# Re-ordering the hand-over from the routing stage to the expert stage of a two-FFN kernel

## The chip, the cores and the metric

One core of a Trainium2 chip. The metric is the device time of one execution in microseconds (us); less is better. TensorE (PE), VectorE (DVE), ScalarE (ACT), GpSimd (POOL) and SyncE (SP) each run their own instruction list in order and meet through semaphores.

## The reference

Three residual steps on x of shape 2 x 2048 x 256 in fp32: half an FFN block, a causal attention, and half of the same FFN block again. The FFN block, for each of the 4096 tokens:

```python
xln = ln1(x); x = x + (sigmoid(xln @ Wr) * (xln @ Wv)) @ Wo; state = xln @ Ws
h = ln2(x)
bids = conf * capital_shares * difficulty + h @ W_aff      # three experts
w = argmax(bids)
out_e = square(relu(h @ K[e])) @ V[e]                      # experts 0, 1
out_2 = ((h @ W1) * sigmoid(state @ W2)) @ W3              # expert 2
y = x + out_w * conf_w / (conf_w + 1e-6)
```

Each token needs only the expert that won.

## The kernel before, in words

Every fp32 product is made of three matmuls on a high and a low part of each operand. So each operand is split: ACT writes the high part, and DVE or POOL writes the low part as a difference.

An FFN block has two stages, and both blocks run the same code.

The **group stage** (`ffn_a_*`) takes 8 groups (g = 0 to 7) of 512 tokens. After the first products (`Wo`, then `x2` adds them), DVE takes row statistics (`stats2`), POOL turns them into scales (`rs2`), ACT normalizes (`z2`), PE transposes (`T2`, two halves by column c), ACT and DVE split the result (`h_hi`, `h_lo`), PE multiplies it by the bid weights (`bids`), ACT copies (`bd`), PE transposes back (`bidT`), DVE sums (`bid_sum`), ACT takes the sigmoid (`conf`), DVE finds the winner (`gates`), PE counts (`prefix`), DVE makes scales and row numbers (`win`, `rank`). DVE's `residual` and POOL's `rowz` fill the rest of the rows, and POOL's `scatter` writes them to DRAM sorted by expert, four indirect DMAs a group.

The **slot stage** (`ffn_b_*`) takes 18 slots (j = 0 to 17) of 256 sorted rows, each with one expert. SP loads rows (`z_in`), POOL loads weight halves (`k_in`). For each slot PE transposes (`sT`), ACT and DVE split (`shi`, `slo`), PE multiplies in four quarters (`K(j,0)`, `K(j,1)`), ACT takes relu (`relu(j,n)`), DVE squares it into a buffer (`sq`), ACT writes the high part (`square`), and POOL the low part (`hrlo(j,n)`, L1663). The last quarter goes through `sigm` and `gated`. PE then multiplies by V (`V(j)`), DVE makes output rows (`orow`), and POOL sends them (`send`).

The first 5 groups settle what is in slots 0 to 7. So the slot stage starts while groups 5, 6 and 7 are still in routing, and their steps are written by hand between those of slots 0 to 6: in `ffn_b_tensor` (L672), `ffn_b_scalar` (L988), `ffn_b_vector` (L1440) and `ffn_b_gpsimd` (L1653). When group 7 has its row numbers, DVE works out slots 8 to 17 (`late_tiles`, `late_places`, `late_starts`, `late_regions`, `late_alone`, `late_numbers`); the last of these raises `flag`, for which slot 8's loads wait. They wait too for the `pads` that POOL writes.

The order of every engine is the order in the text; there is no planner. Tiles share space: the x rows of group 7 lie where slot 1's `hr1_hi` is written, and a wait in `square` guards that.

Of the kernel before, what the change touches and what calls it, by code (L numbers as in the profile page):

```python
# [2452 lines left out]
```

## Time and profile before

| | us |
|---|---|
| median of 3 runs | 1073.57 |
| range of the 3 | 1072.27 to 1075.91 |
| the profiled execution, its own time | 1073.57 |
| its span | 1071.9 |
| PE busy | 913.6 (85%) |
| DVE busy | 741.1 (69%) |
| ACT busy | 587.1 (55%) |
| POOL busy | 546.9 (51%) |

The span is that of the profiled execution, from its first to its last instruction; 1.7 us lie around it. Busy shares are averages over stages with different limits. Times in the rows are from the start of the span. The slot stage of the first FFN begins near 169 us, that of the second near 803 us.

### The profile page before, as it was taken

Reading aid. Unit: us, or ns where it says so; the run is one execution under the profiler, and the core shown is the slowest. Engines: PE = TensorE matmul, PEld = TensorE weight load, DVE = VectorE, ACT = ScalarE, POOL = GpSimd, SP = SyncE. Lnnn points to the kernel's source line nnn. Section 1 sums busy time; section 2 is a strip of 40 time slices with the busy share of each in tenths; the row PEclk is TensorE's granted clock in tenths of the full one; section 3 lists DMA queues with packets and bytes.
Section 4 is the critical chain, followed back from the end, with each engine's and each line's share of the span. In section 5 each row is a group of like instructions: output and inputs, shape, how many; then the busy total and the mean of one; then the engine's idle time right before and its main releaser. Section 6 shows DMA issues by size and latency. Waiting matters only on the chain.

```text
span 1071.9 us, 20295 instructions
## 1 busy us (share of the span) xinstructions
PE 913.6 (85%) x6490; PEld 840.8 (78%) x6490; DVE 741.1 (69%) x1871; ACT 587.1 (55%) x1279; POOL 546.9 (51%) x656
## 2 busy tenths in 40 slices
PE   7989766978799998788998899887877889899986
PEld 6877546978799888677987788766757779899986
DVE  4779986568766665266766667689986778766653
ACT  4767546553555554156554555676646645455552
POOL 3446665566566666470222001267666476566664
PEclk8988878898899999899999999999989989899999
DMA  7323236355555443220111122304255365555542
GB/s 253 119 103 134 119 131 221 116 157 199 167 177 154 147 136 123 74 72 11 60 58 42 40 74 64 100 21 172 87 190 177 102 195 198 156 156 158 158 133 66
DMA packets 72975, 134.58 MB, mean 126 GB/s; under 512 B 7422, under 2 KB 54398, under 8 KB 72704
## 3 DMA queue, kind: packets, MB, share of 16 engines
q0 software_dynamic: 19232, 73.75, 20.4%
q1 hardware_dynamic: 53632, 59.42, 17.8%
q8 instruction: 62, 1.02, 0.4%
q14 instruction: 49, 0.40, 0.1%
HBM read 89.81 MB, written 44.64 MB: 125 GB/s over the span
## 4 chain that ended last, share of the span: by engine, by line
DVE 19%; PE 17%; issue 9%; POOL 6%; ACT 5%; POOLq 2%; DMA 1%; SPq 0%; DVEq 0%; ACTq 0%
PE bank L431 8%; PE banks4to L1993 3%; PE banks4to L431 3%; DVE state_gate L1467 2%; DVE pT_lo L2283 2%; PE bank L2005 1%; POOL out_x L1670 1%; POOLq L1702 1%; POOL hr_lo L1663 1%; ACT p L2153 1%; DVE chunk_max L2273 1%; POOL attn_x L2381 1%; DVE relu_squared L1469 1%; DVE state_gate L1465 1%; ACT pT_hi L2162 1%
## 5 line engine op out<-in xcount | busy, mean ns | idle before, releaser
L1663 POOL TENSOR_TENSOR hr_lo<-relu_squared,hr_hi 128x512 fp32r<-128x512 f32 (+1 forms) x144 | 178.3, 1252 | 113.8 <-ACT hr_hi L1043 61.2
L431 PE MATMUL bank<-v_hi,hr_hi 128*128 x544 | 160.0, 294 | 26.7 <-POOL hr_lo L1663 23.3
L431 PE MATMUL bank<-v_hi,hr_lo 128*128 x544 | 156.7, 288 | 0.0
L431 PE MATMUL bank<-v_lo,hr_hi 128*128 x544 | 156.7, 288 | 0.0
L1455 DVE TENSOR_TENSOR relu_squared<-relu 128x512 f32<-128x512 f32 (+1 forms) x108 | 100.5, 934 | 57.1 <-ACT relu L1017 35.3
L431 PEld LDWEIGHTS bank<-v_hi,hr_hi 128*128 128x128 f32 x544 | 107.0, 197 | 31.4 <-issue 31.2
L1043 ACT CAST hr_hi<-relu_squared 128x512 fp32r<-128x512 f32 (+1 forms) x36 | 21.4, 596 | 194.1 <-DVE relu_squared L1469 194.1
L431 PEld LDWEIGHTS bank<-v_hi,hr_lo 128*128 128x128 f32 x544 | 106.9, 196 | 0.1
L431 PEld LDWEIGHTS bank<-v_lo,hr_hi 128*128 128x128 f32 x544 | 106.8, 196 | 0.0
L1446 DVE TENSOR_TENSOR slot_zT_lo<-banks4to,slot_zT_hi 128x512 fp32r<-128x512 f32 (+1 forms) x68 | 41.9, 655 | 86.8 <-ACT slot_zT_hi L999 83.4
L1599 POOL DMA_INDIRECT routed_rows<-out_rows,row_index x64 | 65.4, 1022 | 50.3 <-DVE row_index L1199 35.0
L1017 ACT ACTIVATE relu<-bank,slot_k_bias,slot_relu 128x256 f32<-128x256 f32 (+1 forms) x144 | 71.3, 545 | 25.1 <-PE bank L431 18.1
L431 PE MATMUL bank<-slot_zT_hi,kx_hi 128*128 128x256 f32 (+1 forms) x288 | 82.7, 287 | 1.3 <-DMA kx_lo<-first_product_halves 1.2
L1561 POOL TENSOR_SCALAR rsqrt_work<-mean_var 128x4 f32<-128x4 f32 x16 | 5.5, 343 | 150.1 <-DVE mean_var L1114 149.9
L431 PE MATMUL bank<-slot_zT_hi,kx_lo 128*128 128x256 f32 (+1 forms) x288 | 81.9, 284 | 0.0
L431 PE MATMUL bank<-slot_zT_lo,kx_hi 128*128 128x256 f32 (+1 forms) x288 | 81.7, 284 | 0.0
L2153 ACT ACTIVATE p<-banks4to,minus_row_max 128x512 f32<-128x512 f32 (+2 forms) x80 | 49.8, 629 | 35.8 <-DVE minus_row_max L2276 27.9
L1030 ACT ACTIVATE hr_hi<-relu 128x512 fp32r<-128x512 f32 (+1 forms) x108 | 66.1, 612 | 4.1 <-issue 1.8
L2162 ACT CAST pT_hi<-bank 128x512 fp32r<-128x512 f32 (+1 forms) x72 | 39.2, 565 | 41.3 <-PE bank L2005 40.8
L431 PE MATMUL bank<-zT_hi,w_hi 128*128 128x512 f32 x96 | 43.7, 455 | 21.0 <-DVE r_gate L1336 18.2
L2283 DVE TENSOR_TENSOR pT_lo<-bank,pT_hi 128x512 fp32r<-128x512 f32 (+1 forms) x72 | 47.0, 658 | 19.5 <-ACT pT_hi L2162 19.0
L431 PEld LDWEIGHTS bank<-slot_zT_hi,kx_hi 128*128 128x128 f32 x288 | 55.5, 193 | 1.9 <-DMA kx_lo<-first_product_halves 1.9
(334 smaller groups left out, 3145.6 us busy)
## 6 DMA issues: line engine op xcount, KB each, us to landing
kx_hi<-first_product_halves POOLq DMA_DIRECT2D x36, 512.0 KB
kx_lo<-first_product_halves POOLq DMA_DIRECT2D x36, 512.0 KB
slot_z<-routed_rows SPq DMA_DIRECT2D x60, 256.0 KB
slot_row<-routed_rows SPq DMA_DIRECT2D x30, 258.0 KB
attn_x<-x_after_ffn SPq DMA_DIRECT2D x16, 256.0 KB, 3.0
attn_out<-x_after_ffn SPq DMA_DIRECT2D x16, 256.0 KB, 2.7
x_after_attention<-attn_out SPq DMA_DIRECT2D x16, 256.0 KB, 2.1
x_rows<-x_after_attention SPq DMA_DIRECT2D x8, 512.0 KB, 4.3
```

The costliest lines, as they stand in the source:

```text
L431: mm = pe.matmul(outv, w(pw), m(pm), start=(n_first and k == 0), stop=(n_last and k == 2))
L1017: last = act.activation(b.r[n % 2][:, h, 0:m], raw, ACT.Relu, bias=b.kb[:, j, at:at + 1], scale=b.fl[:, j:j + 1])
L1030: act.activation(b.hr[j % 2][0][:, 2 * q:2 * q + 2, 0:m], b.r[n % 2][:, :, 0:m], ACT.Square).then_inc(f["hrhi"], 1)
L1446: dve.tensor_tensor(b.sh[j % 2][1][:, part, :, 0:n], slot_bank(b, j, part).rearrange("p (c n) -> p c n", c=CC)[:, :, 0:n], b.sh[j % 2][0][ ...
L1455: dve.tensor_tensor(b.sq[n % 2][:, :, 0:width(j)], one, one, ALU.mult).then_inc(f["sq"], 1)
L1467: r.link(dve.scalar_tensor_tensor(gate, one, b.fl[:, j:j + 1], gate, ALU.mult, ALU.max))
L1599: pool.indirect_dma_start(routed, bass.IndirectOffsetOnAxis(b.posi[g % 2][:, t:t + 1].bitcast(U32), 0), b.rows[g % 2][:, t, :], None).then ...
L1663: pool.tensor_tensor(b.hr[j % 2][1][:, 2 * q:2 * q + 2, 0:m], b.sq[n % 2][:, :, 0:m], b.hr[j % 2][0][:, 2 * q:2 * q + 2, 0:m].bitcast(F32) ...
L1993: mm = pe.matmul(out[:, at:at + n], b.kq[pw][:, q, 0, t * P:(t + 1) * P], part, start=(k == 0 and i == 0 and not last), stop=(k == 2), ski ...
L2153: act.activation(b.p[s % 2][t][:, c * KEYS:c * KEYS + w], bank(("S", s, t, c))[:, 0:w], ACT.Exp, bias=b.nbias[:, s % 2, t:t + 1], accum_ou ...
L2162: act.copy(b.pT[m % 2][0][:, 0:w], b.bank(m % 2)[:, 0:w]).then_inc(a["pthi"], 1)
L2283: dve.tensor_tensor(b.pT[m % 2][1][:, 0:w], b.bank(m % 2)[:, 0:w], b.pT[m % 2][0][:, 0:w].bitcast(F32), ALU.subtract).then_inc(a["ptlo"], 1)
```

## The change

It moves steps within the four hand-written orders, and changes some of the waits and addresses that go with them. No step is added or taken out.

- **Addresses.** The x buffers 2 and 3 change places, so group 7's rows lie under quarters 0 and 1 of slot 1's `hr1_hi`, no longer under quarters 2 and 3. Both halves of the last two groups' T2 go to bank 5 (second halves: bank 0 before).
- **PE.** `prefix(5)` moves ahead of `K(0,1)`. T2 of groups 6 and 7 is cut in two: the first half ahead of `K(1,0)` or `K(3,0)`, the second behind it. `bids(6)` moves behind `sT(2)`, `prefix(6)` ahead of `V(1)`. V(0) no longer waits for group 6's h_lo, nor V(2) for group 7's.
- **ACT.** `h_hi` is cut in two: for group 6 the halves are in slots 0 and 1, for group 7 at the end of slot 2 and in slot 3. `z2(7)` moves ahead of `square(1,0)`, `relu(1,1)` ahead of both, `conf(6)` into slot 2, `bd(6)` behind `gated(1)`. The wait of slot 1's `square` for `residual(7)` and `rowz(7)` moves from quarter 2 to quarter 0.
- **DVE.** `rank(5)` moves ahead of `sq(0,1)`, `stats2(7)` behind `slo(1,1)`, `residual(7)` behind `sq(1,1)`. `h_lo(6)` is cut: one half behind `sq(1,0)`, the other behind `gated(1)`. `bid_sum(6)`, `gates(6)`, `win(6)` are placed in slot 2. `late_regions` moves from slot 5 to slot 6, `late_numbers` from ahead of `slo(7)` to behind `orow(5)`.
- **POOL.** `scatter(5)` moves from behind `hrlo(0,3)` to ahead of `rs2(7)` and `hrlo(0,2)`; `k_in(2)` moves behind `hrlo(0,3)`, and `rowz(7)` ahead of `hrlo(1,0)`.

```diff
 def turned_bank(b, g, c):
-    return b.bank({NG - 1: (5, 0), NG - 2: (7, 0)}.get(g, (0, 1))[c])
+    return b.bank({NG - 1: (5, 5), NG - 2: (7, 5)}.get(g, (0, 1))[c])
...
 def ffn_b_tensor(pe, b, f, s):
     slot.K(0, 0)
+    r.prefix(last - 2)
     slot.K(0, 1)
     slot.sT(1, 0)
     slot.sT(1, 1)
-    r.prefix(last - 2)
+    r.T2(last - 1, (0,))
     slot.K(1, 0)
-    r.T2(last - 1)
+    r.T2(last - 1, (1,))
     slot.K(1, 1)
-    r.bids(last - 1)
     slot.sT(2, 0)
     slot.sT(2, 1)
+    r.bids(last - 1)
     slot.V(0)
     r.bidT(last - 1)
...
+    r.prefix(last - 1)
     slot.V(1)
-    r.prefix(last - 1)
+    r.T2(last, (0,))
     slot.K(3, 0)
-    r.T2(last)
+    r.T2(last, (1,))
...
 def square(j, n):
-        if n == 2 and j == 1:
+        if n == 0 and j == 1:
             act.wait_ge(f["res"], NG)
             act.wait_ge(f["rowz"], NG)
...
 def ffn_b_scalar(act, b, f, s):
     relu(0, 3)
+    r.h_hi(last - 1, (0,))
     gated(0)
     relu(1, 0)
+    relu(1, 1)
+    r.z2(last, range(GT))
     square(1, 0)
-    relu(1, 1)
     square(1, 1)
-    r.h_hi(last - 1)
+    r.h_hi(last - 1, (1,))
     relu(1, 2)
     sigm(1)
+    square(1, 2)
     relu(1, 3)
     shi(2, 0)
     shi(2, 1)
+    gated(1)
     r.bd(last - 1)
-    r.conf(last - 1)
-    r.z2(last, range(GT))
-    square(1, 2)
-    gated(1)
...
 def ffn_b_vector(dve, b, f, r, s):
     sq(1, 0)
-    r.h_lo(last - 1)
+    r.h_lo(last - 1, (0,))
     sq(1, 1)
+    r.residual(last)
     slo(2, 0)
     slo(2, 1)
     sq(1, 2)
-    r.bid_sum(last - 1)
     gated(1)
-    r.residual(last)
+    r.h_lo(last - 1, (1,))
     orow(0)
-    r.gates(last - 1)
...
         elif j == 6:
+            r.late_regions()
             r.late_alone()
-            r.late_numbers()
...
         elif j == 5:
             r.late_starts()
-            r.late_regions()
+        elif j == 6:
+            r.late_numbers()
...
 def ffn_b_gpsimd(pool, b, f, dst, tail, s=None):
     hrlo(0, 0)
+    hrlo(0, 1)
+    tail.scatter(last - 2)
     tail.rs2(last)
-    hrlo(0, 1)
-    tail.k_in(2)
     hrlo(0, 2)
     hrlo(0, 3)
-    tail.scatter(last - 2)
-    hrlo(1, 0)
-    hrlo(1, 1)
+    tail.k_in(2)
     tail.rowz(last)
-    hrlo(1, 2)
-    hrlo(1, 3)
+    for n in range(4):
+        hrlo(1, n)
```

## Rows read from the trace of the kernel before

**Rows 1.** Busy time by stretch (start:end, length, then each engine's busy us).
```profile
168.97:197.93 28.96, 24.34 (x181) 23.54 (x180) 16.70 (x48) 17.54 (x37) 17.57 (x20) 0.88 0.42 143
197.93:233.46 35.53, 29.59 (x230) 28.40 (x229) 25.58 (x56) 20.25 (x42) 21.20 (x20) 0.95 0.47 142
233.46:298.26 64.80, 54.83 (x420) 54.30 (x420) 51.27 (x142) 30.11 (x64) 40.50 (x40) 0.89 0.57 190
803.09:830.68 27.59, 21.70 (x181) 21.17 (x180) 18.36 (x53) 17.98 (x38) 17.17 (x20) 1.00 0.53 179
830.68:866.38 35.70, 29.51 (x230) 28.27 (x228) 26.55 (x56) 20.24 (x42) 21.34 (x20) 0.95 0.47 141
```

**Rows 2.** Timeline of POOL, the last hrlo of two late slots (start, us, instruction, idle before).
```profile
302.03 1.29 POOL L1663 TENSOR_TENSOR hr_lo<-relu_squared,hr_hi 128x512 fp32r<-128x512 f32 x1 [2.00 <-ACT hr_hi L1043]
...
315.49 1.29 POOL L1663 TENSOR_TENSOR hr_lo<-relu_squared,hr_hi 128x512 fp32r<-128x512 f32 x1 [2.00 <-ACT hr_hi L1043]
```

**Rows 3.** Timeline of PE, four of its waits in the stretch that is re-ordered.
```profile
187.40 0.79 PE L518 MATMUL banks4to<-hT_hi,w_bid 128*128 128x512 f32 x1 [3.44 <-DVE hT_lo L1139]
...
219.29 0.63 PE L507 MATMUL banks4to<-ident_sb,out_rows 128*128 128x128 f32 x4 [4.28 <-DVE row_index L1199]
...
283.84 0.58 PE L431 MATMUL bank<-slot_zT_hi,k_hi 128*128 128x256 f32 x1 [5.52 <-DVE slot_zT_lo L1446]
...
822.71 0.50 PE L518 MATMUL banks4to<-hT_hi,w_bid 128*128 128x512 f32 x1 [3.46 <-DVE hT_lo L1139]
```

**Rows 4.** Timeline of DVE, sq(0,0) of the first and of the second FFN.
```profile
171.90 0.68 DVE L1455 TENSOR_TENSOR relu_squared<-relu 128x512 f32<-128x512 f32 x1
...
807.27 0.68 DVE L1455 TENSOR_TENSOR relu_squared<-relu 128x512 f32<-128x512 f32 x1
```

**Rows 5.** Timeline of POOL, the steps that change places in slots 0 and 1.
```profile
174.40 0.20 POOL L1575 TENSOR_SCALAR rsqrt_work<-mean_var 128x4 f32<-128x4 f32 x1 [0.39 <-DVE mean_var L1360]
...
176.25 1.27 POOL L1663 TENSOR_TENSOR hr_lo<-relu_squared,hr_hi 128x512 fp32r<-128x512 f32 x1
...
178.35 0.79 POOL L1622 DMA_DIRECT2D kx_lo<-first_product_halves  x1
...
183.93 1.32 POOL L1599 DMA_INDIRECT routed_rows<-out_rows,row_index  x1 [0.18 <-issue]
...
188.12 0.97 POOL L1599 DMA_INDIRECT routed_rows<-out_rows,row_index  x1 [0.30 <-DVE relu_squared L1455]
...
191.62 2.63 POOL L1589 TENSOR_SCALAR out_rows<-x_rows,rsqrt_work 128x256 f32<-128x256 f32 x4
```

**Rows 6.** Timeline of ACT in slot 2, from relu(2,2) to shi(3,1).
```profile
207.35 1.02 ACT L1017 ACTIVATE relu<-bank,slot_k_bias,slot_relu 128x256 f32<-128x256 f32 x2 [1.30 <-DVE relu_squared L1455]
...
210.21 1.10 ACT L999 CAST slot_zT_hi<-banks4to 128x512 fp32r<-128x512 f32 x2
```

**Rows 7.** Timeline of DVE, single steps beside different work of POOL.
```profile
186.05 0.69 DVE L1139 TENSOR_TENSOR hT_lo<-banks4to,hT_hi 128x512 fp32r<-128x512 f32 x1 [1.75 <-ACT hT_hi L865]
...
202.64 1.15 DVE L1160 TENSOR_TENSOR expert_bids<-expert_bids,conf_rows 128x12 f32<-128x12 f32 x1
...
216.11 1.63 DVE L1467 SCALAR_TENSOR_TENSOR state_gate<-relu,slot_relu,state_gate 128x512 f32<-128x512 f32 x1
...
229.51 0.75 DVE L1467 SCALAR_TENSOR_TENSOR state_gate<-relu,slot_relu,state_gate 128x512 f32<-128x512 f32 x1
```

**Rows 8.** PE alone by stretch, V(3) and V(4): length, busy, granted clock, DMA.
```profile
245.00:254.00 9.00, 8.96 (x53) 0.67 0.16 53
260.00:266.00 6.00, 6.00 (x53) 1.00 0.56 217
```

**Rows 9.** Timelines of POOL, DVE and SP where slot 8 becomes known.
```profile
282.24 0.97 POOL L1606 DMA_INDIRECT routed_rows<-pad_rows,pad_row_index  x1 [0.31 <-issue]
...
282.77 0.16 DVE L1226 CAST slot_numbers<-slot_first_tile 128x11 int32<-128x11 f32 x1
...
287.53 0.94 SPq L1727 DMA_DIRECT2D slot_z<-routed_rows  x2
```

More of the change, by code:

```diff
@@ L122, in at @@
             return nc.alloc_sbuf_tensor_at(name, [P, *shape], dt, offset=base + 4 * word)
-        b.x = [at(f"x_rows{i}", w, [GT, C]) for i, w in enumerate((0, 1024, 4608, 5632, 23056))]
+        b.x = [at(f"x_rows{i}", w, [GT, C]) for i, w in enumerate((0, 1024, 5632, 4608, 23056))]
         b.bd = at("bids_columns", 2048, [GROUP])
@@ L495, in T2 @@
                 else:
-                    pe.wait_ge(f["orow"], 2)
+                    pe.wait_ge(f["hlo"], 2 * g + 1)
             elif g == NG - 2:
@@ L500, in T2 @@
                 else:
-                    pe.wait_ge(f["slo"], 3)
+                    pe.wait_ge(f["posr"], g)
             elif c == 0 and g + 4 <= NG:
@@ L810, in V @@
         if j == 0:
-            pe.wait_ge(f["hlo"], 2 * (NG - 1))
+            pe.wait_ge(f["slo"], 3)
             if s:
@@ L815, in V @@
             pe.wait_ge(f["orow"], j)
-            if j == 2:
-                pe.wait_ge(f["hlo"], 2 * NG)
         row = pe.value_load(b.slots[0:1, 2, j:j + 1], min_val=0, max_val=CC + HC)
@@ L1008, in relu @@
             act.wait_ge(f["flag"], 1)
-        if j == 2 and n == 0:
-            act.wait_ge(f["hrhi"], 4 * j - 1)
+        if j == 1 and n >= 2:
+            act.wait_ge(f["hrhi"], 4 * j + n - 1)
         if 4 * j + n >= 2:
@@ L1077, in ffn_b_scalar @@
         square(j, 0)
-        if j == 4:
+        if j == 2:
+            r.conf(last - 1)
+        elif j == 3:
+            r.h_hi(last, (1,))
+        elif j == 4:
             r.conf(last)
@@ L1081, in ffn_b_scalar @@
         square(j, 1)
-        if j == 3:
-            r.h_hi(last)
         relu(j, 2)
@@ L1091, in ffn_b_scalar @@
         gated(j)
-        if j == 3:
+        if j == 2:
+            r.h_hi(last, (0,))
+        elif j == 3:
             r.bd(last)
@@ L1488, in ffn_b_vector @@
     sq(0, 0)
-    r.stats2(last)
     r.win(last - 2)
+    r.rank(last - 2)
     sq(0, 1)
@@ L1493, in ffn_b_vector @@
     slo(1, 1)
-    r.rank(last - 2)
+    r.stats2(last)
     sq(0, 2)
@@ L1502, in ffn_b_vector @@
     sq(1, 2)
-    r.bid_sum(last - 1)
     gated(1)
-    r.residual(last)
+    r.h_lo(last - 1, (1,))
     orow(0)
-    r.gates(last - 1)
     for j in range(2, NSLOT):
         sq(j, 0)
-        if j == 3:
-            r.h_lo(last)
+        if j == 2:
+            r.bid_sum(last - 1)
+        elif j == 3:
+            r.h_lo(last, (1,))
         sq(j, 1)
-        if j == 4:
+        if j == 2:
+            r.gates(last - 1)
+        elif j == 4:
             r.gates(last)
@@ L1522, in ffn_b_vector @@
             slo(j + 1, 1)
-        if j == 2:
-            r.win(last - 1)
         sq(j, 2)
@@ L1527, in ffn_b_vector @@
         if j == 2:
+            r.win(last - 1)
             r.rank(last - 1)
@@ L1532, in ffn_b_vector @@
         orow(j - 1)
-        if j == 3:
+        if j == 2:
+            r.h_lo(last, (0,))
+        elif j == 3:
             r.bid_sum(last)
@@ L1659, in hrlo @@
         pool.wait_ge(f["sq"], 4 * j + n + 1)
-        if j < 2 and n == 2:
+        if j < 2 and n == 0:
             pool.wait_ge(f["res"], NG - 1 + j)
```

## The prediction

> **What bounds the kernel now.** I read the page first: TensorE is busy for 85% of the span, but that is a mean over stages, so I went on to the timeline of TensorE around the hand-over. There it stands still at four kinds of places: for h_lo(6) ahead of bids(6), for row numbers ahead of T2(7), for the winners ahead of prefix(7), and for slo(7), which sits on VectorE behind the late tables; three of them are in [rows 3]. I call the start of K(j,0) the clock of slot j. By the stretches in [rows 1], K(0,0) to K(2,0) takes 28.96 us, K(2,0) to K(4,0) 35.53, K(4,0) to K(8,0) 64.80; in the second FFN the first two are 27.59 and 35.70. Then I read the timeline of POOL and the chain of waits behind slot 8: the last hrlo of a slot comes every 13.46 us [rows 2], in a ring hrlo, k_in, send, hrlo, gated, hrlo. TensorE's own work for a slot fills less than that (6.2 us of K, 1.0 of sT, 5.9 of V). So from slot 8 on GpSimd's ring sets the pace, and a shift of slot 8 reaches the end of the FFN almost whole. The barrier and the second FFN lie behind it, so shifts of both FFNs add.
>
> The moved orders are enforced by program order, so I follow them step by step with the durations of the trace, in the first FFN's times.
>
> **First stretch, K(0,0) to K(2,0).** Nothing up to sq(0,0) changes; it ends at 172.58 [rows 4]. VectorE now does win(5) and rank(5), some 2 us of small instructions, ahead of sq(0,1), where it did stats2(7), about as much: hrlo(0,1) ends near 177.5 as before [rows 5]. GpSimd then has, without a gap: scatter(5), 5.2 (183.93 to 189.09), rs2(7), 1.9 (174.40 to the hrlo at 176.25), two hrlo at 1.3, k_in(2), 1.6, and rowz(7), 2.6 [rows 5]. With 0.2 at each of two turns that is 14.3, so rowz(7) ends near 191.8. Before, it stood behind the scatter too, but slot 1's first two squares did not wait for it.
>
> Now they do: square(1,0) waits for rowz(7) (`rowz` at 8), and ScalarE's list behind it waits too. ScalarE then has square(1,0), square(1,1), the second half of h_hi(6) (0.65 each, 1.9), then relu(1,2), sigm, square, relu(1,3) and both shi(2), 3.96 from 207.35 to 211.31 [rows 6]: 197.6. VectorE has slo(2,0) and slo(2,1) (the first can start 0.5 earlier: 0.75 counts), sq(1,2) 0.7, and gated(1): 0.5, then 0.75 or 1.65, then 0.7. The middle one, L1467, reads two tiles of SBUF; beside a hrlo it takes 1.63, beside a scatter 0.75 [rows 7]. Here hrlo(1,2) starts as sq(1,2) ends, so I take 1.65. Last comes the second half of h_lo(6), 0.7: 202.6.
>
> TensorE's list is K(1,1), sT(2), bids(6), V(0), bidT(6), K(2,0). K(1,1) is done near 184 and sT(2) by 189; bids(6) needs that last h_lo, and V(0), whose own inputs have been there since 187, is queued behind it. So a wait of 3.44 [rows 3] becomes one of about 14. TensorE starts bids(6) at 202.7. After such gaps its granted clock has been low: V(3), which came after one of 3.5, took 8.6 us at 0.67, V(4) 5.9 at 1.00 [rows 8], that is between the two levels of 1.2 and 2.4 GHz, and at the upper one. I take bids 2.0, V(0) 7.0 and bidT 0.4: K(2,0) at 212.1 against 197.93, 14.2 later.
>
> One row speaks against the clock's part: after 3.46 idle at 822.71 the first bids matmul took 0.50, not 0.79 [rows 3]. The Trainium skill ("TensorE: Matmul & The Clock Gate", HAM oscillation) has it that each wait of that kind costs twice, as the engine starts again at half rate. By that rule the sum is as above; by the row at 822.71 it would be 2 us less per FFN. A gap of 14 is four times either, so I follow the slow case.
>
> In the second FFN sq(0,0) ends at 807.95, that is 635.37 later [rows 4], so K(2,0) would start at 847.5 against 830.68: 16.8 later. The bounds of each: 0 to 3.6 less (no hold of VectorE beside POOL, up to 0.9; a hrlo(0,1) 0.7 earlier; full clock, 2.0). Near the slow end but not at it, I take 1 off each: 13.2 and 15.8.
>
> **Second stretch, K(2,0) to K(4,0).** The wait for row numbers (4.28, [rows 3]) should shrink, as prefix(6) stands ahead of V(1). But its winners need conf(6), which is now behind square(2,0), and gates(6) is behind sq(2,1). From K(2,0): first quarter 1.7, relu 1.0, sq 0.7, bid_sum and conf 0.9, relu(2,1) and sq(2,1) 1.8, gates 3.4 (one of its instructions held as in 202.64 [rows 7]): prefix at +9.7, while TensorE has been out of work since +6.9. With the reload of V(1)'s row number 0.9 and V(1) 5.9 it is at +16.5. Then rank(6) behind gated(2) and win(6), T2's first half, at +17.6; K(3), both T2 halves, sT, bids and V(2) take 15, and bidT(7) waits 1.5 for bd(7), behind gated(3), plus 0.6: +34.7. Before 35.53 and 35.70: 0.8 and 1.0 come back.
>
> **Third stretch, K(4,0) on.** Slots 4 and 5 keep their order. In slot 6 the 5.52 wait for slo(7) [rows 3] goes: late_regions and late_alone fit into VectorE's wait for shi(7), about 4.4 us. It would bring GpSimd's hrlo(6,3) 3.6 forward: then the pads (3.6) are what it waits for. What is late next is the flag. late_numbers (2.7) now comes behind gated(6) and orow(5), beside two hrlo, so it ends near 288 in old times against 282.93 [rows 9]. SP's load of slot 8's rows waited until 287.53 for the pads to land, so it is only 0.5 to 1 later. But TensorE comes to sT(8) near 286, where it was at 291.75; it must wait for the load until 291.5 or 292, and V(6) is behind that in its queue, and may run slowly (2.7, as V(3)). k_in(8) waits for the flag too, and GpSimd's send(5) and hrlo(7,0) behind it. So the two meet near the old time of slot 8: bounds are 3.6 less (only the ring counts) and 2 more (slow V(6)). I take 0.5 less in each FFN.
>
> **Addresses and banks** cost nothing by themselves; what pays is the moved wait, counted above. The other cuts on ScalarE and VectorE issue the same instructions, with fewer waits in their old places; ScalarE no longer stands ahead of conf(6) with slot 1's squares behind it, but it stands ahead of square(1,0) for rowz(7) in its place, so hrlo(1,3) moves by 1 us at most.
>
> **Sum.** First FFN 13.2 - 0.8 - 0.5 = 11.9; second 15.8 - 1.0 - 0.5 = 14.3; together 26.2. The profiled execution's own time is 1073.57 (span 1071.9 and 1.7 around it), the median as well. 1073.6 + 26.2 = 1099.8 us.
>
> **Rivals.**
> (a) *Half of it*: VectorE is not held, the clock stays up, and the ring takes the 3.6 of slot 6. Per FFN 2.6 less in the first stretch, 3.1 in the third: 1099.8 - 11.4 = 1088.4. For it: the row at 822.71. Against it: V(3) and L1467 at 216.11.
> (b) *Made good in the ring*: TensorE gains on a 13.46 ring with about 12.4 of work; ten slots at 1.1 give back up to 10 per FFN: about 1080. Against it: the ring itself starts late, as hrlo(2,0) needs K(2,0).
> (c) *Faster*: the mechanism is the early h_lo. If it ends by 189 in place of 202.6, bids(6) costs no more than before, and the change keeps what it removes: 4.28 and 5.52 of waits with 1.4 and 2.2 of slow clock after them, 13.4 per FFN: 1073.6 - 26.8 = 1046.8. It decides from there: GpSimd's string of 14.3 would have to be nearly gone, and every piece of it is in [rows 5].
> (d) *Nothing*: the late h_lo costs 13 and the same 13 come back in slots 3 and 6: 1073.6.
> (e) *More*: V(1) or V(6) slow as well and the flag later by a ring's wait: 3 to 5 more per FFN, about 1108.
>
> The Trainium skill ("SBUF — State Buffer", Who interferes with whom) says that a VectorE instruction with two inputs in SBUF and a GpSimd one that reads SBUF exclude each other for a whole instruction. By it, late_numbers beside hrlo(6,2) and hrlo(6,3) stretches by up to 2.6, as I assumed; if it did not, the flag would come 2.6 earlier, and the sum would be that of (a)'s third stretch. L1467's two durations agree with it.
>
> **Chances.** Forecast with its range of 1092 to 1107: 0.66; (a) 0.13; (b) 0.06; (e) beyond 1107: 0.05; (c) 0.07; (d) 0.03. A measurement of this kernel tells 0.3% (3 us) from no change. Faster 0.07, same 0.03, slower 0.90. The range goes from 1085, which takes in (a), to 1108.
>
> **What would show it.** Right: in both FFNs TensorE idle for 12 to 15 us ahead of bids(6), ended by hT_lo L1139; rowz(7) ending near 192 with square(1,0) right behind it; no wait over 1.5 ahead of T2(7); no 5.5 us wait ahead of K(7), but one ahead of sT(8) of 4 to 6. Wrong: bids(6) starting before 190 (then c), the last hrlo of slot 7 over 3 us earlier with respect to K(4,0) (then a), or stretches from K(8,0) to the end shorter than before (then b).

## The result: 3.1% slower

| | before | changed |
|---|---|---|
| median, runs of one chip | 1074.01 us (4 runs) | 1107.60 us (4 runs) |
| range | 1072.27 to 1075.91 | 1106.64 to 1108.64 |
| span of the profiled execution | 1071.9 us | 1106.7 us |
| mean granted clock of TensorE | 0.939 | 0.913 |

The ratio is 1.0312, with a 95% interval of 1.0292 to 1.0333. The forecast was 1099.8 us, 26.2 more, in a range of 1085 to 1108. The medians differ by 33.6: the time lies in the range, 0.4 us below its upper end, 7.8 above the forecast and close to rival (e).

The first view is again the busy time by stretch, cut at the starts of K(0,0), K(2,0), K(4,0), K(8,0) and K(12,0) of the changed kernel (columns as in [rows 1]; three stretches of the first FFN, then three of the second, then K(8,0) to K(12,0) of the first):

```profile
167.34:210.79 43.45, 25.69 (x180) 24.38 (x180) 21.91 (x54) 20.48 (x43) 21.74 (x24) 0.74 0.36 118
210.79:246.07 35.28, 30.49 (x231) 29.55 (x229) 22.67 (x56) 17.31 (x36) 18.45 (x16) 0.90 0.36 113
246.07:316.98 70.91, 56.35 (x419) 55.62 (x420) 53.07 (x141) 30.98 (x65) 42.78 (x41) 0.88 0.52 177
820.09:862.98 42.89, 25.12 (x181) 23.82 (x180) 21.91 (x54) 20.48 (x43) 21.77 (x24) 0.75 0.37 124
862.98:898.28 35.30, 30.39 (x231) 29.46 (x229) 22.75 (x56) 17.31 (x36) 18.38 (x16) 0.90 0.37 114
898.28:968.99 70.71, 56.08 (x419) 55.35 (x420) 52.99 (x141) 30.98 (x65) 42.85 (x41) 0.88 0.51 170
...
316.98:366.32 49.34, 49.34 (x419) 49.34 (x417) 27.07 (x41) 30.45 (x65) 30.53 (x31) 1.00 0.57 165
```

and the last of these in the kernel before:

```profile
298.26:350.25 51.99, 50.15 (x418) 49.38 (x417) 32.08 (x45) 30.90 (x66) 32.00 (x31) 1.00 0.54 157
```

Set against [rows 1], the first stretch is 14.5 and 15.3 us longer, the second 0.2 and 0.4 shorter, the third (to K(8,0)) 6.1 and 6.8 longer. The next four slots are then 2.7 and 3.0 shorter: TensorE is busy for all of the 49.34 us, 12.33 a slot, where before it idled for 1.8 in 51.99. Slots 12 to 17 give +1.1 and -0.8. Per FFN that is 18.8 and 17.9 from K(0,0) to K(17,0). What lies before the first K(0,0) is 1.6 shorter, what lies between the FFNs and at the end 0.3 shorter. 18.8 + 17.9 - 1.9 = 34.8, the difference of the spans.

**The wait.** Timeline of TensorE in the changed kernel, its waits over 2 us between K(0,0) and sT(8) but for the one ahead of prefix(7) (3.49, of 3.5 before), and at the end bids(6) of the second FFN:

```profile
187.28 1.11 PE L768 MATMUL banks4to<-ident_sb,slot_z 128*128 128x128 f32 x4 [4.04 <-DVE hT_lo L1143]
...
201.31 0.79 PE L518 MATMUL banks4to<-hT_hi,w_bid 128*128 128x512 f32 x1 [12.92 <-DVE hT_lo L1143]
...
220.18 0.18 PE L530 MATMUL banks4to<-winner_bf,tri_sb 128*128 128x12 bf16 x1 [2.51 <-DVE winner_bf L1180]
...
292.81 0.58 PE L431 MATMUL bank<-slot_zT_hi,k_hi 128*128 128x256 f32 x1 [3.04 <-DVE slot_zT_lo L1450]
...
308.54 0.90 PE L768 MATMUL banks4to<-ident_sb,slot_z 128*128 128x128 f32 x3 [7.08 <-DMA slot_z<-routed_rows]
...
853.68 0.80 PE L518 MATMUL banks4to<-hT_hi,w_bid 128*128 128x512 f32 x1 [12.91 <-DVE hT_lo L1143]
```

The 3.44 ahead of bids(6) [rows 3] has become 12.92, and the 4.28 ahead of T2(7) is gone, with a wait of 2.51 ahead of prefix(6) instead. A wait of 4.04 ahead of sT(2), for the first half of h_lo(6), is new. At the end 3.04 stands where 5.52 stood, and 7.08 stands ahead of sT(8), where there was no wait at all.

**Where the 12.92 comes from.** Timeline of POOL, the string that answers to [rows 5]:

```profile
175.19 1.26 POOL L1672 TENSOR_TENSOR hr_lo<-relu_squared,hr_hi 128x512 fp32r<-128x512 f32 x1 [2.26 <-DVE relu_squared L1459]
176.64 1.12 POOL L1608 DMA_INDIRECT routed_rows<-out_rows,row_index  x1 [0.18 <-issue]
...
180.62 1.04 POOL L1608 DMA_INDIRECT routed_rows<-out_rows,row_index  x1 [0.30 <-issue]
181.72 0.20 POOL L1584 TENSOR_SCALAR rsqrt_work<-mean_var 128x4 f32<-128x4 f32 x1
...
183.59 2.49 POOL L1672 TENSOR_TENSOR hr_lo<-relu_squared,hr_hi 128x512 fp32r<-128x512 f32 x2
...
186.66 0.57 POOL L1631 DMA_DIRECT2D kx_lo<-first_product_halves  x1
187.27 3.56 POOL L1598 TENSOR_SCALAR out_rows<-x_rows,rsqrt_work 128x256 f32<-128x256 f32 x4
191.66 2.48 POOL L1672 TENSOR_TENSOR hr_lo<-relu_squared,hr_hi 128x512 fp32r<-128x512 f32 x2 [0.83 <-ACT hr_hi L1030]
```

ScalarE's square(1,0) and the second shi(2), and VectorE's slo(2), gated(1) and the second half of h_lo(6):

```profile
190.95 1.15 ACT L1030 ACTIVATE hr_hi<-relu 128x512 fp32r<-128x512 f32 x2 [4.20 <-POOL out_rows L1598]
...
195.32 1.11 ACT L999 CAST slot_zT_hi<-banks4to 128x512 fp32r<-128x512 f32 x2
```
```profile
195.97 1.29 DVE L1450 TENSOR_TENSOR slot_zT_lo<-banks4to,slot_zT_hi 128x512 fp32r<-128x512 f32 x2 [6.63 <-ACT slot_zT_hi L999]
...
198.29 1.63 DVE L1471 SCALAR_TENSOR_TENSOR state_gate<-relu,slot_relu,state_gate 128x512 f32<-128x512 f32 x1
200.57 0.68 DVE L1143 TENSOR_TENSOR hT_lo<-banks4to,hT_hi 128x512 fp32r<-128x512 f32 x1
```

Read downward, each step begins as the one that it needs ends, with the steps between left out. GpSimd works with no gap over 0.3 from the scatter to the end of rowz(7) at 190.83; ScalarE starts square(1,0) 0.12 later, ended by `POOL out_rows`; its list runs to 196.4, VectorE's to 201.25, and TensorE starts 0.06 after that. In the second FFN the chain of waits holds the same string to 853.68.

**Where the 7.08 comes from.** Timeline of DVE: the step of late_alone that took long, the last step of late_numbers, and slo(8):

```profile
287.24 0.22 DVE L1312 SCALAR_TENSOR_TENSOR table_work_slots<-table_work_slots,table_work_e 128x11 f32<-128x11 f32 x1
287.49 3.23 DVE L1311 TENSOR_TENSOR table_work_slots<-table_work_slots 128x11 f32<-128x11 f32 x1
...
301.20 0.17 DVE L1230 CAST slot_numbers<-slot_first_tile 128x11 int32<-128x11 f32 x1
...
310.31 0.69 DVE L1450 TENSOR_TENSOR slot_zT_lo<-banks4to,slot_zT_hi 128x512 fp32r<-128x512 f32 x1 [7.75 <-ACT slot_zT_hi L999]
```

POOL beside it (hrlo(6,0) and hrlo(6,1), k_in(8), and slot 7's hrlo), and SP's load of slot 8's rows:

```profile
288.13 2.55 POOL L1672 TENSOR_TENSOR hr_lo<-relu_squared,hr_hi 128x512 fp32r<-128x512 f32 x2
...
302.65 0.58 POOL L1631 DMA_DIRECT2D kx_hi<-first_product_halves  x1 [3.51 <-issue]
...
306.49 2.51 POOL L1672 TENSOR_TENSOR hr_lo<-relu_squared,hr_hi 128x512 fp32r<-128x512 f32 x2
...
312.60 1.39 POOL L1672 TENSOR_TENSOR hr_lo<-relu_squared,hr_hi 128x512 fp32r<-128x512 f32 x1 [3.60 <-DVE relu_squared L1459]
...
316.00 1.29 POOL L1672 TENSOR_TENSOR hr_lo<-relu_squared,hr_hi 128x512 fp32r<-128x512 f32 x1 [2.01 <-ACT hr_hi L1043]
```
```profile
302.68 0.94 SPq L1734 DMA_DIRECT2D slot_z<-routed_rows  x2
```

The flag is up at 301.37. It releases two things within 0.03 us: the load of the rows, and POOL's k_in(8) with 1 MB of weights. Before, the rows were issued at 287.53 [rows 9] and k_in(8) at 291.50. The first transposes of slot 8 start 5.86 us after the load was issued. In both FFNs of this kernel and of c, e1, e2, e3 and e5 it is 5.6 to 6.1; the two issues are together in all of them.

### The profile page after: what moved, and what is told of

The parts are those of the page before. It is cut to its first block, busy times and chain, and to the rows that moved or that the text cites. A ratio compares the mean times of both kernels' runs of the same rounds, so it can differ in the third digit from the quotient of the medians.

```text
span 1106.7 us, 20301 instructions
## 1 busy us (share of the span) xinstructions
PE 926.6 (84%) x6490; PEld 853.2 (77%) x6490; DVE 737.5 (67%) x1871; ACT 587.9 (53%) x1279; POOL 547.5 (49%) x656
## 4 chain that ended last, share of the span: by engine, by line
PE 19%; DVE 18%; issue 8%; POOL 5%; ACT 5%; DMA 2%; POOLq 2%; SPq 0%; DVEq 0%; ACTq 0%
PE bank L431 10%; PE banks4to L2000 3%; PE banks4to L431 3%; DVE state_gate L1471 2%; DVE pT_lo L2290 2%; PE bank L2012 1%; ACT p L2160 1%; DVE chunk_max L2280 1%; POOL attn_x L2388 1%; POOL out_x L1679 1%; POOLq L1709 1%; DVE relu_squared L1459 1%; POOL hr_lo L1672 1%; DMA slot_z<-routed_rows 1%; ACT relu L1017 1%
## 5 line engine op out<-in xcount | busy, mean ns | idle before, releaser
L431 PE MATMUL bank<-v_hi,hr_hi 128*128 x544 | 163.7, 301 | 19.9 <-POOL hr_lo L1672 14.9
L431 PE MATMUL bank<-v_hi,hr_lo 128*128 x544 | 160.1, 294 | 0.0
L431 PE MATMUL bank<-v_lo,hr_hi 128*128 x544 | 159.9, 294 | 0.0
L1459 DVE TENSOR_TENSOR relu_squared<-relu 128x512 f32<-128x512 f32 (+1 forms) x108 | 96.7, 898 | 73.4 <-ACT relu L1017 48.0
L431 PEld LDWEIGHTS bank<-v_hi,hr_hi 128*128 128x128 f32 x544 | 111.1, 204 | 23.3 <-issue 23.0
L431 PEld LDWEIGHTS bank<-v_hi,hr_lo 128*128 128x128 f32 x544 | 110.8, 204 | 0.3
L431 PEld LDWEIGHTS bank<-v_lo,hr_hi 128*128 128x128 f32 x544 | 110.3, 203 | 0.0
L1017 ACT ACTIVATE relu<-bank,slot_k_bias,slot_relu 128x256 f32<-128x256 f32 (+1 forms) x144 | 71.2, 544 | 43.8 <-PE bank L431 41.4
L768 PE MATMUL banks4to<-ident_sb,slot_z 128*128 128x128 f32 x256 | 38.1, 292 | 26.4 <-DMA slot_z<-routed_rows 18.3
```

The costliest lines, as they stand in the source:

```text
L431: mm = pe.matmul(outv, w(pw), m(pm), start=(n_first and k == 0), stop=(n_last and k == 2))
L768: mm = pe.transpose(slot_bank(b, j, part)[:, c * SLOT + t * P:c * SLOT + (t + 1) * P], b.sz[j % 2][:, part, t, c * P:(c + 1) * P], b.ident[:])
L1017: last = act.activation(b.r[n % 2][:, h, 0:m], raw, ACT.Relu, bias=b.kb[:, j, at:at + 1], scale=b.fl[:, j:j + 1])
L1459: dve.tensor_tensor(b.sq[n % 2][:, :, 0:width(j)], one, one, ALU.mult).then_inc(f["sq"], 1)
```

## The experiments

The kernel before had medians of 1078.31, 1076.93 and 1078.38 us on the chips of the experiments, so each ratio is to the kernel before on the same chip, with its 95% interval. The profiles in the table are of single executions on these chips, and the one of the kernel before (1073.57) is of another: between two rows a few us in all can be the chip's or the execution's. Changes of place are read from the starts of the K matmuls. The table has the first and second FFN of each profile; "to 17" is K(0,0) to K(17,0).

| kernel | K(0,0) to K(2,0) | to K(4,0) | to K(8,0) | to K(12,0) | to 17 |
|---|---|---|---|---|---|
| before | 28.96 / 27.59 | 35.53 / 35.70 | 64.80 / 63.94 | 51.99 / 52.29 | 249.3 / 247.1 |
| changed | 43.45 / 42.89 | 35.28 / 35.30 | 70.91 / 70.71 | 49.34 / 49.27 | 268.1 / 265.0 |
| c, changed again | 43.46 / 43.98 | 35.42 / 34.08 | 70.73 / 72.05 | 49.26 / 49.33 | 268.5 / 266.2 |
| e1 | 36.16 / 36.52 | 36.57 / 35.48 | 70.82 / 72.09 | 49.28 / 49.37 | 261.8 / 260.1 |
| e2 | 30.14 / 29.06 | 42.78 / 42.15 | 70.67 / 72.75 | 49.28 / 49.27 | 262.1 / 260.0 |
| e3 | 40.70 / 39.26 | 34.06 / 35.17 | 72.23 / 70.57 | 49.33 / 49.34 | 263.4 / 261.1 |
| e4 | 42.45 / 42.46 | 34.05 / 35.21 | 63.39 / 63.01 | 52.19 / 52.44 | 259.9 / 260.6 |
| e5 | 28.27 / 29.20 | 35.55 / 35.85 | 72.58 / 72.39 | 49.33 / 49.34 | 254.8 / 253.7 |
| e6 | 36.13 / 34.97 | 36.53 / 36.23 | 63.16 / 62.74 | 52.83 / 52.70 | 256.5 / 254.1 |
| e7 | 43.18 / 43.32 | 35.19 / 34.30 | 70.20 / 69.92 | 49.33 / 49.27 | 265.6 / 263.7 |
| v1 | 29.03 / 29.14 | 35.72 / 35.68 | 61.84 / 61.29 | 52.40 / 52.62 | 247.2 / 246.4 |
| v2 | 28.54 / 28.40 | 35.56 / 35.71 | 61.52 / 61.87 | 52.61 / 52.56 | 246.8 / 246.1 |
| v3 | 27.96 / 29.21 | 30.89 / 32.45 | 62.01 / 61.70 | 52.82 / 52.17 | 243.7 / 243.8 |
| v4 | 28.31 / 29.03 | 30.81 / 31.17 | 65.53 / 63.59 | 49.28 / 49.82 | 241.4 / 241.2 |

### e1: the second half of h_lo(6) ahead of slo(2)

```diff
 # changed kernel, ffn_b_vector
     r.residual(last)
+    r.h_lo(last - 1, (1,))
     slo(2, 0)
     slo(2, 1)
     sq(1, 2)
     gated(1)
-    r.h_lo(last - 1, (1,))
```

> The changed kernel with one step moved on VectorE: the second half of h_lo(6) stands ahead of slo(2), no longer behind gated(1). Theory A (what I predicted: V(0) and K(2,0) are queued on TensorE behind bids(6), which waits for that h_lo): h_lo can run at 192.6 in place of 200.6, so bids(6) and K(2,0) come 8 us earlier in each FFN, 1107.6 - 16 = 1092 us. Theory B (the price is set by GpSimd's ring, as hrlo(2,0) can't start before k_in(3) and send(0) are issued, near 209 against 215.2): 6 us in each FFN, 1095.6 us, with TensorE's wait ahead of bids(6) shorter by 8 all the same. Theory C (the late h_lo is harmless, the loss lies in the late tables): within 2 us of 1107.6.

Measured: 1099.08 us, ratio 1.0187 [1.0162, 1.0212]. TensorE, bids(6), and POOL, hrlo(2,0) (x2 with the next):

```profile
198.24 0.80 PE L518 MATMUL banks4to<-hT_hi,w_bid 128*128 128x512 f32 x1 [4.95 <-DVE hT_lo L1143]
...
213.94 2.51 POOL L1672 TENSOR_TENSOR hr_lo<-relu_squared,hr_hi 128x512 fp32r<-128x512 f32 x2
```

The wait fell by 8.0, but K(2,0) came 7.3 and 6.4 earlier and K(17,0) only 6.3 and 4.9. hrlo(2,0) starts 42.15 after K(0,0), against 47.83 in the changed kernel (215.17 after 167.34): 5.7 earlier, and 4.1 in the second FFN. It starts as send(0) ends, so there GpSimd's own list is what holds. Theory C is out. The time does not tell A (a ratio of 1.0168) from B (1.0201); the stretches are nearer to B.

### e2: V(0) and K(2) ahead of bids(6)

```diff
 # changed kernel, ffn_b_tensor
     slot.sT(2, 1)
-    r.bids(last - 1)
     slot.V(0)
-    r.bidT(last - 1)
     slot.K(2, 0)
     slot.K(2, 1)
+    r.bids(last - 1)
     slot.sT(3, 0)
     slot.sT(3, 1)
+    r.bidT(last - 1)
     r.prefix(last - 1)
```

> The changed kernel with TensorE's order alone changed: V(0) and K(2) stand ahead of bids(6), and bidT(6) behind sT(3). VectorE, ScalarE and GpSimd are as in the changed kernel. Theory A (the queue behind bids(6) is the whole price): V(0) starts at 188, K(2,0) when slo(2) is done, at 197.5 against 210.8, 13.3 earlier in each FFN: 1081 us. Theory B (GpSimd's ring: hrlo(1,3), k_in(3) and send(0) end near 209, so hrlo(2,0) gains 6): 1107.6 - 12 = 1095.6 us. Theory C (late tables): 1107.6.

Measured: 1099.44 us, ratio 1.0191 [1.0167, 1.0215].

```profile
200.64 0.58 PE L431 MATMUL bank<-slot_zT_hi,k_hi 128*128 128x256 f32 x1 [2.21 <-DVE slot_zT_lo L1450]
...
217.56 0.19 PE L530 MATMUL banks4to<-winner_bf,tri_sb 128*128 128x12 bf16 x1 [7.12 <-DVE winner_bf L1180]
```
```profile
212.57 1.28 POOL L1672 TENSOR_TENSOR hr_lo<-relu_squared,hr_hi 128x512 fp32r<-128x512 f32 x1
```

ScalarE's bd(6), the step ahead of relu(2,0) in its list:

```profile
209.04 0.69 ACT L871 ACTIVATE bids_columns<-banks4to,bid_bias 128x512 f32<-128x512 f32 x1 [4.20 <-PE banks4to L518]
```

K(2,0) starts 13.3 and 13.8 us earlier, nearly the whole of the first stretch's loss, and K(17,0) only 6.0 and 5.0: theory A (1081 us, a ratio of 1.0065) is out, and B fits. The rest comes back as 7.12 ahead of prefix(6). hrlo(2,0) is at 42.07 after K(0,0), as in e1, and so is the total. But the equal totals do not show one bound. hrlo(2,0) starts as send(0) ends in both. K(3,0), 56.5 and 56.7 after K(0,0), stands behind prefix(6) and V(1), and here the winners are late since relu(2,0) is queued on ScalarE behind bd(6), which waits for bids(6), now behind K(2) on TensorE. So each cure meets GpSimd's list and, next to it, the winners of group 6; no run parts the two.

### e3: addresses and slot 1's waits as before

```diff
 # changed kernel
-enumerate((0, 1024, 5632, 4608, 23056))
+enumerate((0, 1024, 4608, 5632, 23056))
...
-        if n == 0 and j == 1:
+        if n == 2 and j == 1:
...
-        if j < 2 and n == 0:
+        if j < 2 and n == 2:
```

> The changed kernel with the x buffers at their old places and slot 1's waits for residual(7), z2(7) and rowz(7) back at quarter 2. Theory A (these waits pay, but ScalarE waits for rowz(7) ahead of square(1,2) too, a few steps on): the second half of h_lo(6) is 3 us earlier, 1107.6 - 6 = 1101.6 us. Rival (the moved wait is the whole price of the first stretch, 14.5 and 15.3): 1107.6 - 28 = 1080 us. Rival 2 (no part of it): 1107.6 us.

Measured: 1102.55 us, ratio 1.0225 [1.0206, 1.0245]. The wait ahead of bids(6) is 9.75 in place of 12.92, and K(17,0) comes 4.7 and 3.9 earlier. So the wait for rowz(7) at quarter 0 is a part of the string, worth more than the 6 us expected. The rest stands with the wait at quarter 2: square(1,2) still waits 1.38 for rowz(7), and the last h_lo still comes behind gated(1).

```profile
202.68 0.79 PE L518 MATMUL banks4to<-hT_hi,w_bid 128*128 128x512 f32 x1 [9.75 <-DVE hT_lo L1143]
```

### e4: the late tables as before

```diff
 # changed kernel, ffn_b_vector
         elif j == 6:
-            r.late_regions()
             r.late_alone()
+            r.late_numbers()
...
             r.late_starts()
-        elif j == 6:
-            r.late_numbers()
+            r.late_regions()
```

> The changed kernel with late_regions and late_numbers at their old places (slot 5, and ahead of slo(7)). The trace after shows K(4,0) to the end of the second FFN 2.9 us longer than before (208.4 against 205.5), with a wait of 7.1 ahead of sT(8). Theory A (the later flag costs this): 1107.6 - 6 = 1101.8 us, K(4,0) to K(8,0) back at 64 to 65 us, no wait for rows ahead of sT(8). Theory B (my prediction: this part gives back 0.5 in each FFN, and the excess comes from elsewhere): 1108.6 us.

Measured: 1100.54 us, ratio 1.0218 [1.0192, 1.0245]. TensorE at K(7), and SP's load of slot 8:

```profile
292.51 0.58 PE L431 MATMUL bank<-slot_zT_hi,k_hi 128*128 128x256 f32 x1 [5.49 <-issue]
```
```profile
296.37 0.94 SPq L1733 DMA_DIRECT2D slot_z<-routed_rows  x2
```

The 5.49 is back, the wait ahead of sT(8) is gone, and K(4,0) to K(12,0) is 4.7 and 4.5 shorter. The moved tables cost more than the wait that they remove. In time they cost about 10 us, more than the 6 expected.

### c: the changed kernel once more

> The changed kernel itself, once more, beside the three runs below. All theories: its ratio to the kernel before is 1.031, TensorE's time from K(0,0) to K(17,0) 268 and 265 us in the two FFNs.

Measured: 1111.51 us, ratio 1.0323 [1.0289, 1.0357], on the chip of e5, e6 and e7. It agrees with the 1.0312 above.

### e5: the kernel before, with the late tables of the change alone

```diff
 # kernel before, ffn_b_vector
         elif j == 6:
+            r.late_regions()
             r.late_alone()
-            r.late_numbers()
...
             r.late_starts()
-            r.late_regions()
+        elif j == 6:
+            r.late_numbers()
```

> The kernel before with the change's places for late_regions and late_numbers and nothing else. Theory A (the parts add: putting them back took 4.6 us per FFN off K(4,0) to K(12,0)): 4 to 5 us slower in each FFN, ratio 1.008, with a wait of 5 to 8 us ahead of sT(8) that ends with the rows' DMA. Theory B (the later flag hurts only a TensorE that is late from the first stretch): no difference, ratio 1.000. My prediction: 0.5 us faster in each FFN, ratio 0.999.

Measured: 1083.01 us, ratio 1.0055 [1.0032, 1.0078]. By the stretches it costs 5.5 and 6.5, by the time 6 in all. The two fit: of the 12.0 of the stretches, 2.6 are made good outside the slot stages (the spans differ by 9.4), and 3.4 can be put to the chip (the kernel before has a median of 1076.93 there, and 1073.57 in its profile). No difference (1.000) and the prediction's 0.999 are out; A's 1.008 lies just above the interval. The wait is there without any other part of the change:

```profile
296.03 0.69 PE L766 MATMUL banks4to<-ident_sb,slot_z 128*128 128x128 f32 x2 [8.10 <-DMA slot_z<-routed_rows]
...
290.32 0.94 SPq L1728 DMA_DIRECT2D slot_z<-routed_rows  x2
```

### e6: e1 and e4 together

> The changed kernel with both repairs: the second half of h_lo(6) ahead of slo(2), and the late tables at their old places. Theory A (two prices that add, 5.6 and 4.6 in each FFN): 20.4 us less than the changed kernel, ratio to the kernel before 1.012. Theory B (one wait hides the other, so the ring absorbs one of them): about 11 us less, ratio 1.021.

Measured: 1089.09 us, ratio 1.0115 [1.0080, 1.0149]. e1 took 0.0125 off the ratio, e4 0.0094, the two together 0.0197 of a sum of 0.0219: within the intervals they add. Theory B (1.021) is out. What is left is 7.2 and 7.4 in the first stretch, where TensorE still waits for the two halves of h_lo(6), 4.70 ahead of sT(2) and 4.95 ahead of bids(6). The first half is late because sq(1,0) waits 4.78 for hrlo(0,2), which now stands behind scatter(5) and rs2(7): 16.7 after K(0,0) against 10.2 before. e3's part was not undone with them.

```profile
214.93 0.18 PE L530 MATMUL banks4to<-winner_bf,tri_sb 128*128 128x12 bf16 x1 [3.75 <-DVE winner_bf L1180]
```

GpSimd's place in slot 2 does not explain what is left: hrlo(2,0) starts 42.1 after K(0,0), and 42.4 in the kernel before, and still K(17,0) is 7.2 later. The last hrlo of slot 2 is 1.8 later than before, that of slot 3 7.6, as K(3,0) starts at 56.5 against 42.9. V(1) now stands behind prefix(6), waits 3.75 for the winners and takes 8.4; before, it stood ahead of it and took 5.8. No run puts prefix(6) back, so this is read from the trace and not tested.

### e7: slot 6 sends before it loads

```diff
 # changed kernel, ffn_b_gpsimd
+        if j == 6:
+            send(j - 1)
         if j + 2 < NSLOT:
             tail.k_in(j + 2)
-        send(j - 1)
+        if j != 6:
+            send(j - 1)
```

> The changed kernel with one swap on GpSimd in slot 6: send(5) is issued ahead of k_in(8), so that GpSimd doesn't stand before the flag with send(5) queued, and the 1 MB of weight halves leaves 2.6 us after slot 8's rows, not with them. Theory A (flag releases both loads at once, they share the DMA engines, and GpSimd's wait of 3.5 is on the ring): the wait ahead of sT(8) shrinks from 7.1 by 1.5 to 2.5, and 2 us per FFN are saved, 4 in all. Theory B (only the flag's own lateness): wait unchanged at 7.1, time within 1 us of the changed kernel.

Measured: 1108.05 us, ratio 1.0295 [1.0261, 1.0328].

```profile
303.12 0.94 SPq L1737 DMA_DIRECT2D slot_z<-routed_rows  x2
```
```profile
307.41 0.90 PE L768 MATMUL banks4to<-ident_sb,slot_z 128*128 128x128 f32 x3 [5.89 <-DMA slot_z<-routed_rows]
...
303.51 0.60 POOL L1631 DMA_DIRECT2D kx_hi<-first_product_halves  x1
```

With k_in(8) 0.39 behind the load, not 0.03 ahead of it, the transposes start 4.29 after the load in place of 5.86, and K(17,0) comes 2.9 and 2.5 earlier than in c (of the 2.9, 1.9 arise behind K(12,0), far from the swap). v4 has a third point: there the weights leave 2.5 after the rows, and the transposes start 3.54 after the load (3.4 and 3.49 in its second FFN). In time the interval of e7 overlaps that of c: that the wait became shorter is shown, that the kernel became faster is not.

### v1: the kernel before, with prefix(7) behind V(3)

```diff
 # kernel before, ffn_b_tensor
-    r.prefix(last)
     slot.V(3)
+    r.prefix(last)
```

> The kernel before with prefix(7) moved behind V(3) on TensorE, nothing else. V(3)'s inputs are ready at 234, while prefix(7) waits for the winners until 243.8 and V(3) is queued behind it, as V(0) was behind bids(6) in the changed kernel. Theory A (a queue on TensorE pays as far as the ring of GpSimd follows): K(5,0) comes 6 us earlier, send(3) with it, and the ring keeps 3 to 4 in each FFN: 7 us less, ratio 0.9935. Theory B (the ring alone sets the pace): ratio 1.000.

Measured: 1071.2 us, ratio 0.9931 [0.9909, 0.9952]. K(4,0) to K(8,0) is 3.0 and 2.6 shorter. A ready V is no longer queued behind a step that is not. The ratio is that of theory A (0.9935), and 1.000 is out; K(17,0) comes only 2.1 and 0.8 earlier in the one profile, so most of the 7 us stands on the comparison on one chip.

### v2: v1, with T2(7) behind K(3,1)

```diff
-    r.T2(last)
     slot.K(3, 1)
+    r.T2(last)
```

> The run above and, in addition, T2(7) moved behind K(3,1), so that TensorE doesn't stand for row numbers ahead of K(3,1) (4.3 us). Theory A: 4 to 5 us less on TensorE up to K(4,0), of which the ring keeps 2 to 2.5 in each FFN: 5 us less than the run above, ratio 0.989. Theory B (ring alone): as the run above.

Measured: 1071.05 us, ratio 0.9921 [0.9896, 0.9945], the same as v1. K(2,0) to K(4,0) is unchanged (35.56 and 35.71), with a new wait of 2.5 ahead of bids(7): the wait moved. Theory A (0.989) lies just outside the interval.

### v3: v1, and nothing of slot 1 behind conf(6)

```diff
 # v1, ffn_b_scalar
     r.bd(last - 1)
-    r.conf(last - 1)
     r.z2(last, range(GT))
     square(1, 2)
     gated(1)
+    r.conf(last - 1)
 # v1, ffn_b_vector
     sq(1, 2)
-    r.bid_sum(last - 1)
-    gated(1)
     r.residual(last)
+    gated(1)
     orow(0)
+    r.bid_sum(last - 1)
     r.gates(last - 1)
```

> v1 and, in addition, slot 1 freed: ScalarE does z2(7), square(1,2) and gated(1) ahead of conf(6), VectorE does residual(7) ahead of gated(1) and bid_sum(6) and gates(6) behind orow(0). In the kernel before, GpSimd stood 8.2 us ahead of hrlo(1,2). Theory A (GpSimd's ring carries what it gains in slot 1 to the end, TensorE allowing): hrlo(1,3) ends 6 us earlier, K(4,0) 6 earlier, 12 us less than v1 over both FFNs, ratio 0.983. Theory B (TensorE's queue holds it back, as it waits for row numbers ahead of K(3,1)): 2 us or less per FFN, ratio 0.990.

Measured: 1064.96 us, ratio 0.9878 [0.9853, 0.9904]. POOL, hrlo(1,2) in v3, and below it in the kernel before:

```profile
194.84 2.84 POOL L1663 TENSOR_TENSOR hr_lo<-relu_squared,hr_hi 128x512 fp32r<-128x512 f32 x2 [0.83 <-ACT hr_hi L1030]
```
```profile
202.47 2.52 POOL L1663 TENSOR_TENSOR hr_lo<-relu_squared,hr_hi 128x512 fp32r<-128x512 f32 x2 [8.21 <-ACT hr_hi L1030]
```

Counted from K(0,0) the ring is 6.0 earlier there (27.5 against 33.5), and K(2,0) to K(4,0) is 4.8 and 3.2 shorter than in v1: slot 1's squares were held behind the slow answer of routing, and they feed the ring. But K(17,0) comes only 3.5 and 2.5 earlier than in v1. Theory A, by which the ring carries the whole 6 to the end (0.983), lies outside the interval, and B's 0.990 inside.

### v4: v3, with late_numbers behind slo(7) and a scatter of group 7 later

```diff
 # v3, ffn_b_vector
         elif j == 6:
             r.late_alone()
-            r.late_numbers()
...
             slo(j + 1, 1)
+        if j == 6:
+            r.late_numbers()
 # v3, ffn_b_gpsimd
-            tail.scatter(last)
+            tail.scatter(last, range(0, 3))
...
         hrlo(j, 2)
+        if j == 5:
+            tail.scatter(last, range(3, GT))
```

> v3 and, in addition, late_numbers between slo(7) and sq(6,2), so that K(7) doesn't wait for it, and the fourth scatter of group 7 between hrlo(5,2) and hrlo(5,3), where GpSimd waits 2 us for ScalarE. The flag stays ahead of the landing of the pads. Theory A (ring): 1.3 us per FFN from the scatter, 1 from K(7): ratio 0.979. Theory B (loads of slot 8 hold TensorE at sT(8) wherever K(7) is): ratio as v3.

Measured: 1065.11 us, ratio 0.9866 [0.9842, 0.9890]. By the stretches 2.3 and 2.6 less than v3, but the total cannot be told from it. The wait ahead of K(7) is 3.69 and 2.22 (5.52 and 5.61 before), and one of 3.76 and 4.21 ahead of sT(8) is new: a part of the late tables' move brings a part of its wait (8.10 in e5). Theory A (0.979) is out. v3 and v4 beat both kernels, by 1.2% and 1.3% against the one before.

## Why the prediction held, and where it missed

**First stretch: right in its steps, and in size as a whole.** Counted from K(0,0): rowz(7) ended at 23.5 (22.8 predicted), the last h_lo at 33.9 (33.6), K(2,0) started at 43.45 (43.1 worked out, 42.1 taken). The second FFN had 42.89 (44.4 worked out, 43.4 taken). GpSimd's string, 14.3 in the sum, was 14.4 (176.45 to 190.83). rowz(7) itself took 3.56, not the 2.6 of [rows 5]; hrlo and k_in were shorter. Bids, V(0) and bidT took 9.5 (9.4). V(0) alone, by stretches of PE in the changed kernel (columns as in [rows 8]; V(1) and V(2) below it):

```profile
203.50:210.40 6.90, 6.90 (x48) 0.77 0.50 153
221.50:229.50 8.00, 8.00 (x48) 0.65 0.00 1
238.00:243.60 5.60, 5.60 (x49) 1.00 0.37 144
```

Of the signs named beforehand, the idle time of 12 to 15 ended by hT_lo, square(1,0) right behind rowz(7), and no wait over 1.5 ahead of T2(7) all came. e2 then shows what the prediction had not said: with the whole 13.5 of the first stretch taken away only 5 to 6 came back at the end. The rest was lost anyway, since GpSimd's list and the winners of group 6 were late too.

**Second stretch: 0.2 and 0.4 less where 0.8 and 1.0 were put down.** prefix(6) came at +9.4 (9.7, though its terms add up to 9.5). Two terms missed and nearly cancel. V(1) was costed at 5.9; it ran at 0.65 of the clock, behind the 2.51 wait, and took 8.6. So it ended at +18.9, not +16.5. In exchange the 1.1 put down ahead of T2(7) did not come, as TensorE was late itself; bidT(7) waited 1.35 (1.5 put down), and the steps between took 0.7 less than their 15.

**Third stretch: the step that failed.** The prediction's "Third stretch, K(4,0) on" took 0.5 off each FFN, with bounds of 3.6 less and 2 more. Measured are 4.6 and 3.0 more (6.1 and 6.8 to K(8,0), then -1.5 and -3.8 to K(17,0)). Both lie outside the bounds. In old times (12.61 earlier), its terms were:

- "late_regions and late_alone fit into VectorE's wait, about 4.4 us". They took 7.3 (284.49 to 291.77), of which 3.23 is the one instruction on 128x11 above; its neighbours of the same form take 0.17. It ends at 290.72, with GpSimd's two hrlo (to 290.68). So K(7) still waited 3.04, and TensorE came to sT(8) at 288.9, not at 286. The Trainium skill ("SBUF — State Buffer", Who interferes with whom) has it that such a pair excludes each other for a whole instruction. The trace agrees (3.23 beside the two, 0.17 without); the prediction used the rule for late_numbers and not for these. The size could be read beforehand: the kernel before has the same instruction at 276.32 beside two hrlo, and late_alone took 5.0 there and late_regions 2.1 (the line stands below).
- "the flag near 288": 288.8. Right within 1.
- "SP's load only 0.5 to 1 later": 2.5 later (290.1 against 287.53), as 1.3 passes between the flag and the issue.
- "it must wait until 291.5 or 292": until 295.9. The load took 5.86, with 1 MB of weights released by the same flag; in e7, with the weights 0.4 behind, 4.29. The wait of "4 to 6" was 7.08.
- "the two meet near the old time of slot 8": they did not. slo(8) stands ahead of sq(7,2) on VectorE, so the late rows held the ring as well: hrlo(7,2) waited 3.60, and slot 7's last hrlo ended 71.2 after K(4,0), against 69.9 before. hrlo(6,3) had come 3.0 earlier (3.6 predicted). The gain was there and was lost in one slot.

VectorE in the kernel before, the long instruction of late_alone:

```profile
276.32 3.22 DVE L1307 TENSOR_TENSOR table_work_slots<-table_work_slots 128x11 f32<-128x11 f32 x1
```

Of the signs for this stretch, the 5.5 ahead of K(7) is gone but 3.04 is left, and 7.08, not 4 to 6, stands ahead of sT(8). e4 takes this out of the changed kernel and finds 4.7 and 4.5; e5 puts it alone into the kernel before and finds the same wait of 8.

**The rivals.** (c) and (d) fell: the late h_lo cost what it was put down at. (a) fell: VectorE was held (1.63), the clock was low (0.77 in V(0)), and nothing of slot 6's 3.6 was kept. (b)'s mechanism is real and small: TensorE does gain on the ring once it has no waits, 2.7 and 3.0 in slots 8 to 11, but only until it catches up. The sign set against the prediction for (b), stretches from K(8,0) to the end shorter than before, did come: of the 20.4 and 21.7 that slot 8 was late, 1.5 and 3.8 were made good. The prediction puts TensorE's work for a slot at 13.1 in one place and 12.4 in (b); it took 12.33. (e) named V(1) or V(6) slow and a later flag, 3 to 5 more per FFN and about 1108. Its number came, its terms only in part: V(1) was slow, which was made good within the second stretch, and the flag was up when forecast. That the total stayed in the range, by 0.4 us, with one of three stretches outside its bounds, is in part luck. The spans differ by 34.8, 8.6 more than the 26.2 of the sum. By its terms that is 8.6 in the third stretch (4.6 + 3.0 against -1.0), 1.2 in the second, 0.8 in the first, and 1.9 less outside the slot stages, 8.7 with the rounding.

**Open.** What is left in e6, 1.15%, was not taken apart by a run; the trace points to scatter(5) ahead of hrlo(0,2) and to V(1) behind prefix(6). Whether GpSimd's list or the winners of group 6 set what e1 and e2 leave is not shown. Whether e7 gains time was not settled.

## What to carry to other kernels

A step moved ahead on an in-order engine is paid by all that stands behind its wait, so ask what each moved wait has queued behind it, and follow that string over every engine to the end: here steps on four engines, each sensibly placed by itself, made one string whose last h_lo ended 34 us after K(0,0). TensorE's idle time is worth only what the next bound leaves of it; two different cures of a 13 us wait gave 5 to 6 us, because other steps were late as well. A table that releases loads belongs early, and what one flag releases together competes.
